# Tokens scattered to fixed regions of a table, tiles loaded by register address, results scattered to token order

## The edit

`x_table` has a region of 1024 rows for each expert (17,408 rows of 130 words with the padding, 9.05 MB). It is filled with an empty row near the start of the program. VectorE now routes in three parts (tiles 0 to 3, 4 and 5, 6 and 7); the first part moves into the attention loop. The count matmuls start from a constant that adds the expert's region, so the count is the row in the table, and GpSimd scatters each token's row (with its number and its second slot in two further words) there, twice. `places`, `begun`, the inverting matmuls and `rows_i` go. SyncE loads each tile of 128 rows at an address read into a register. GpSimd computes each row's destination from the two further words and scatters the result of every tile to `y_table` in token order; after the last, four plain loads bring all results back. Around the linear attention some work changes its order.

```diff
+ROW = C + 2
+ROWS = E2 * TOK + (TILES - E2 - TOK // P + 1) * P
...
 @block.sync
+            sp.wait_ge(s["warm_ready"], 2)
+            sp.dma_start(x_table.rearrange("(p n r) c -> p n (r c)", p=P, r=8),
+                         empty.rearrange("p (o c) -> p o c", o=1).to_broadcast([P, ROWS // P // 8, 8 * ROW]))\
+                .then_inc(s["table_ready"], 16)
             sp.wait_ge(s["x2_ready"], 2)
             load_experts(0, slice(0, 5))
...
-            store_tokens(1)
-            for m in range(ROUNDS):
-                n = min(2, TILES - 2 * m)
-                sp.wait_ge(s["y_ready"], DONE["y_ready"] + m + 1)
-                sp.dma_start(y_rows[2 * m * P:(2 * m + n) * P].rearrange("(t p) c -> p t c", t=n),
-                             ys[:, m % 4, 0:n * P].rearrange("p (t c) -> p t c", t=n)).then_inc(y_stored[m % 4], 16)
+            sp.wait_ge(s["at_ready"], DONE["at_ready"] + 1)
+            sp.wait_ge(s["x_put"], 2 * NT * 16)
+            for j in range(TILES):
+                if j >= GATHERS:
+                    sp.wait_ge(s["xg_T"], DONE["xg_T"] + TURN_OF[j - GATHERS] + 1)
+                    sp.wait_ge(s["dst_ready"], TURN_OF[j - GATHERS] + 1)
+                first = sp.value_load(at_i[0:1, j:j + 1], min_val=0, max_val=ROWS - P)
+                sp.dma_start(xg[:, j % GATHERS, :], x_table[bass.ds(first, P), :]).then_inc(xg_in[TURN_OF[j] % 5], 16)
+            for k in range(4):
+                sp.wait_ge(y_put[k], put(k, TILES))
+            for k in range(4):
+                sp.dma_start(yg[:, 2 * k:2 * k + 2, :, :],
+                             y_table.rearrange("(p t k) c -> p t k c", t=NT, k=2)[:, 2 * k:2 * k + 2, :, :])\
+                    .then_inc(y_back[k], 16)
...
 @block.tensor
+            def rank_first_part():
+                pe.wait_ge(s["sel_ready"], DONE["sel_ready"] + 1)
+                pe.wait_ge(s["xTu_ready"], 5)
+                add_region(5, RANK_COL)
+                for t in range(3):
+                    count_before(t, 5, RANK_COL + (t + 1) * E2, 3 - t)
+                count_upto(0, 4, 5, RANK_COL)
...
+                if p == 23:
+                    rank_first_part()
...
-            keep_clock(12, 4)
             pe.wait_ge(s["sel_ready"], DONE["sel_ready"] + 2)
-            rank_half(1, 2).then_inc(s["ranks_mm"], 1)
-            keep_clock(10, 4)
-            pe.wait_ge(s["starts_ready"], DONE["starts_ready"] + 1)
-            for hf in range(2):
-                pe.wait_ge(s["places_ready"], DONE["places_ready"] + hf + 1)
-                for k in range(2):
-                    for t in range(4 * hf, 4 * hf + 4):
-                        m = mm(ps[:, 3, 0:32], places[:, k * NT + t, :], begun[:, k * NT + t, :],
-                               start=(hf == 0 and k == 0 and t == 0), stop=(k == 1 and t == NT - 1))
-            m.then_inc(s["rows_mm"], 1)
-            keep_clock(15, 4)
+            count_before(4, 2, E2, 4)
+            count_before(5, 2, 2 * E2, 3)
+            count_upto(4, 6, 2, 0)
+            keep_clock(9, 4)
+            pe.wait_ge(s["sel_ready"], DONE["sel_ready"] + 3)
+            count_before(6, 2, 3 * E2, 2)
+            count_before(7, 2, 4 * E2, 1)
+            count_upto(6, 8, 2, 2 * E2)
+            keep_clock(32, 4)
...
-            turn_half(1, 1, tokens, "x2h_ready", DONE["x2h_ready"] + NT, "xh_T")
             turn_half(0, 5, lambda i: q3p[:, i, :], "q3_ready", 1, "q3T")
+            pe.wait_ge(s["ctx_ready"], DONE["ctx_ready"] + 1)
+            pe.wait_ge(s["q3T_ready"], 1)
+            turn_half(1, 5, tokens, "x2h_ready", DONE["x2h_ready"] + NT, "xh_T")
+            causal_scores(0)
             pe.wait_ge(s["xT_ready"], 4)
             project_in(1, 3, 1, "k3_mm")
...
-            pe.wait_ge(s["k3T_ready"], 1)
-            pe.wait_ge(s["ctx_ready"], DONE["ctx_ready"] + 1)
-            causal_scores(0)
...
 @block.scalar
+            act.wait_ge(s["table_ready"], 16)
             for j, bank in enumerate((4, 3, 4)):
                 query_stack(0, j, bank)
...
 @block.gpsimd
-            for j in range(TILES):
-                if j >= GATHERS:
-                    pool.wait_ge(s["xg_T"], DONE["xg_T"] + TURN_OF[j - GATHERS] + 1)
-                g.indirect_dma_start(out=xg[:, j % GATHERS, :], out_offset=None, in_=x_rows,
-                                     in_offset=bass.IndirectOffsetOnAxis(ap=rows_i[:, j:j + 1], axis=0))\
-                    .then_inc(xg_in[TURN_OF[j] % 5], 16)
...
-            for t in range(NT):
-                for k in range(2):
-                    g.indirect_dma_start(out=yg[:, k, t, :], out_offset=None, in_=y_rows,
-                                         in_offset=bass.IndirectOffsetOnAxis(ap=slot_i[:, k * NT + t:k * NT + t + 1], axis=0))\
-                        .then_inc(yg_in[t], 16)
+            def scatter_tokens(n, tiles):
+                pool.wait_ge(s["slots_ready"], n + 1)
+                for t in tiles:
+                    for k in range(2):
+                        g.indirect_dma_start(out=x_table, out_offset=bass.IndirectOffsetOnAxis(ap=slot_of[:, k, t:t + 1], axis=0),
+                                             in_=rows_out[:, t, :], in_offset=None).then_inc(s["x_put"], 16)
+
+            pool.wait_ge(s["table_ready"], 16)
+            scatter_tokens(0, range(0, 4))
+            scatter_tokens(1, range(4, 6))
+            scatter_tokens(2, range(6, 8))
+
+            def destinations(n):
+                pool.wait_ge(xg_in[n % 5], gathered(n))
+                for j in range(*TURNS[n]):
+                    m = g.tensor_scalar(dst[:, j:j + 1], xg[:, j % GATHERS, C + 1:C + 2], own[:, j:j + 1],
+                                        xg[:, j % GATHERS, C:C + 1], ALU.is_equal, ALU.add)
+                m.then_inc(s["dst_ready"], 1)
+
+            for n in range(4):
+                destinations(n)
+            for m in range(ROUNDS):
+                pool.wait_ge(s["y_ready"], DONE["y_ready"] + m + 1)
+                pool.wait_ge(s["dst_ready"], TURN_OF[min(2 * m + 1, TILES - 1)] + 1)
+                for j in range(2 * m, min(2 * m + 2, TILES)):
+                    g.indirect_dma_start(out=y_table, out_offset=bass.IndirectOffsetOnAxis(ap=dst[:, j:j + 1], axis=0),
+                                         in_=ys[:, m % 4, j % 2 * P:(j % 2 + 1) * P], in_offset=None,
+                                         bounds_check=2 * TOK - 1, oob_is_err=False).then_inc(y_put[m % 4], 16)
+                if m + 4 < len(TURNS):
+                    destinations(m + 4)
...
 @block.vector
+            def slots_of(n, bank, at_):
+                ts = PARTS[n]
+                n_t = ts.stop - ts.start
+                dve.wait_ge(s["ranks_mm"], DONE["ranks_mm"] + n + 1)
...
+                link(v.tensor_tensor(picked[:, :, ts, :], rt[:, 1:3, ts, :], counted, ALU.mult))
+                link(v.tensor_reduce(slot[:, :, ts], picked[:, :, ts, :], AX.X, ALU.add))
+                v.tensor_copy(slot_i[:, :].rearrange("p (k t) -> p k t", k=2)[:, :, ts], slot[:, :, ts])
+                v.tensor_copy(rows_out[:, ts, C + 1], slot[:, 1, ts]).then_inc(s["slots_ready"], 1)
...
-            ranks(0, 0)
-            find_places(0)
-            for step in second_half[0:3]:
-                step()
+            next_part[1]()
+            next_part[2]()
             choose(1)
-            ranks(1, 2)
-            slots_begin(2)
-            slots_end()
-            find_places(1)
-            rows_of_slots()
+            last_part[0]()
+            slots_of(1, 2, 0)
+            last_part[1]()
+            last_part[2]()
+            choose(2)
+            slots_of(2, 2, 2 * E2)
+            tiles_of_experts(2)
+            tiles_at()
             experts_of_tiles()
...
+            for e in range(12, E2):
+                low_weights(e)
             low_gathered(0)
             for j in range(TILES):
                 multiply2(j)
-                if 2 <= j < 6:
-                    low_weights(10 + j)
```

More of the change, by code:

```diff
@@ L122, in hybrid_kernel @@
         gathered = lambda n: 16 * sum(end - first for first, end in TURNS[n % 5:n + 1:5])
-        y_stored = [*x_loaded, s["pack_a_in"], s["pack_b_in"]]
+        y_put = [ctx.enter_context(nc.semaphore(f"y_put{k}")) for k in range(4)]
+        y_back = [*x_loaded, s["pack_a_in"], s["pack_b_in"]]
+        put = lambda k, tiles: 16 * sum(1 for j in range(tiles) if j // 2 % 4 == k)
         w3_in = w2_in[0:2]
-        yg_in = [ctx.enter_context(nc.semaphore(f"yg_in{k}")) for k in range(NT)]
-        x_rows = nc.dram_tensor("x_rows", (TOK, C), F32, kind="Internal").ap()
-        y_rows = nc.dram_tensor("y_rows", (TILES * P, C), F32, kind="Internal").ap()
+        x_table = nc.dram_tensor("x_table", (ROWS, ROW), F32, kind="Internal").ap()
+        y_table = nc.dram_tensor("y_table", (2 * TOK, C), F32, kind="Internal").ap()
         ps = ctx.enter_context(nc.psum_tensor("ps", [P, 8, BANK], F32))
@@ L272, in hybrid_kernel @@
         first_of = sb("first_of", [P, E2])
```

(105 more changed lines are left out.)

118 lines of the change are left out of this document (53 added, 65 removed).

## What the kernel has to compute

```python
router_logits = x @ router_w.T
top_vals, top_idx = jax.lax.top_k(router_logits, 2)
weights = softmax(top_vals)
for each expert e:                      # 16 experts
    hid = silu(x @ gate_w[e]) * (x @ up_w[e])
    out += combine[:, e, None] * (hid @ down_w[e])
```

## The kernel as it stood

| what | before |
|---|---|
| time, median of 3 runs | 373.01 us (372.17 to 373.35) |
| the profiled execution: time, span | 373.94 us, 372.0 us |
| PE, DVE, ACT, POOL busy | 89%, 66%, 49%, 44% |
| routing, from the last normalised token tile to the first expert matmul | 140.8 to 162.9 us |
| expert stage (31 tiles) | 162.9 to 217.6 us |
| from there to the last transposes ahead of the causal scores | 217.6 to 250.8 us |
| 31 gathers from `x_rows` on POOL | 979 ns each, issue to landing 3.0 us |
| 16 gathers from `y_rows` on POOL | 944 ns each, issue to landing 2.5 us |
| 15 stores to `y_rows`, 128 KB each, by the SyncE queue | 2.6 us to landing |
| 2 stores to `x_rows`, 256 KB each, by the SyncE queue | 2.4 us to landing |
| 4 expert loads of 1536 KB by the SyncE queue | 6.5 us to landing |

### One profiled run, no edit

The page is one execution under the profiler, slowest core; times in us unless marked ns, Lnnn a source line. Parts: engine busy times, 40 slices in busy tenths (PEclk is TensorE's granted clock), DMA queues, the critical chain, the costliest instruction groups (busy, mean ns, idle before and its releaser), DMA issues.

```text
span 372.0 us, 5560 instructions
## 1 busy us (share of the span) xinstructions
PE 331.7 (89%) x1720; PEld 231.2 (62%) x1733; DVE 245.1 (66%) x615; ACT 180.9 (49%) x455; POOL 164.1 (44%) x169
## 2 busy tenths in 40 slices
PE   6989978899999968678999995679999889999995
PEld 2464234477777844436878751457778757877773
DVE  2465687565778887728777734577757797566562
ACT  1262344596677653214545421347832646654562
POOL 9600000899146000077762037731441364996554
PEclk9999999999999996789999998989999989999999
DMA  6000006021220130012468144100000400000000
GB/s 218 18 0 3 0 1 213 0 62 67 76 98 0 42 157 31 0 46 48 100 72 86 43 114 163 49 8 2 3 0 0 171 0 0 3 0 1 2 28 28
DMA packets 10587, 18.14 MB, mean 49 GB/s; under 512 B 1232, under 2 KB 6224, under 8 KB 10432
## 3 DMA queue, kind: packets, MB, share of 16 engines
q1 hardware_dynamic: 9056, 14.71, 11.8%
q0 software_dynamic: 1504, 3.08, 5.6%
HBM read 14.71 MB, written 3.08 MB: 48 GB/s over the span
## 4 chain that ended last, share of the span: by engine, by line
PE 69%; DVE 15%; ACT 5%; issue 4%; POOL 3%; DMA 3%; POOLq 0%; SPq 0%; DVEq 0%; ACTq 0%
PE ps L564 5%; PE ps L374 4%; PE ps L663 4%; PE ps L860 4%; PE ps L849 4%; PE ps L665 4%; PE ps L537 4%; PE ps L664 4%; PE ps L554 3%; PE ps L765 3%; POOL area L1441 3%; PE ps L789 2%; PE ps L674 2%; PE ps L767 2%; PE ps L766 2%
## 5 line engine op out<-in xcount | busy, mean ns | idle before, releaser
L1403 POOL TENSOR_TENSOR hid_lo<-area_s,hid_hi 128x512 fp32r<-128x512 f32 x32 | 41.3, 1291 | 27.7 <-ACT hid_hi L1198 27.7
L1432 POOL DMA_INDIRECT area_s<-x_rows,rows_i x31 | 30.3, 979 | 50.5 <-DVE rows_i L1864 39.8
L374 PE MATMUL ps<-warm,ones_bf 128*128 128x512 bf16 x156 | 47.2, 451 | 6.0 <-DVE mv L1981 4.1
L1996 DVE TENSOR_TENSOR area_s<-ps,area_s 128x512 f32<-128x512 f32 x32 | 22.1, 691 | 21.1 <-ACT area_s L1191 17.5
L374 PEld LDWEIGHTS ps<-warm,ones_bf 128*128 128x128 bf16 x164 | 17.6, 114 | 28.3 <-issue 11.9
L1191 ACT ACTIVATE area_s<-ps 128x512 f32<-128x512 f32 x32 | 19.1, 597 | 25.1 <-PE ps L665 25.0
L663 PE MATMUL ps<-x_hi,w_hi 128*128 128x512 f32 x64 | 29.0, 453 | 1.8 <-DVE area_s L2001 1.8
L1676 DVE TENSOR_REDUCE m<-ps 128x2 f32<-128x512 f32 x24 | 16.5, 689 | 15.6 <-PE ps L537 15.4
L564 PE MATMUL ps<-area_c,area_s 128*128 128x96 f32 x192 | 26.3, 280 | 0.2 <-ACT area_s L1077 0.2
L564 PEld LDWEIGHTS ps<-area_c,area_s 128*128 128x128 f32 x192 | 23.7, 191 | 2.8 <-ACT area_s L1077 0.5
L665 PE MATMUL ps<-x_hi,w_lo 128*128 128x512 f32 x64 | 25.4, 397 | 0.0
(11 more groups left out here) (324 smaller groups left out, 845.1 us busy)
## 6 DMA issues: line engine op xcount, KB each, us to landing
w_raw<-experts_in SPq DMA_DIRECT2D x4, 1536.0 KB, 6.5
w_raw<-experts_in SPq DMA_DIRECT2D x1, 1920.0 KB, 7.4
y_rows<-area_s SPq DMA_DIRECT2D x15, 128.0 KB, 2.6
pack<-pack_in SPq DMA_DIRECT2D x1, 1370.5 KB, 8.9
w_raw<-experts_in SPq DMA_DIRECT2D x1, 1152.0 KB, 5.4
x<-x_in SPq DMA_DIRECT2D x2, 256.0 KB, 2.7
x_rows<-xh SPq DMA_DIRECT2D x2, 256.0 KB, 2.4
out<-x SPq DMA_DIRECT2D x2, 256.0 KB, 2.1
```

Source lines behind the costliest of these rows:

```text
L374: mm(ps[:, bank, :], ones_bf[:, :], warm[:, :], start=True, stop=True)
L1403: g.tensor_tensor(hid_lo[:, u, :], hid3[:, u, :], hid_hi[:, u, :].bitcast(F32), ALU.subtract).then_inc(s["hid_split"], 1)
L1432: g.indirect_dma_start(out=xg[:, j % GATHERS, :], out_offset=None, in_=x_rows, in_offset=bass.IndirectOffsetOnAxis(ap=rows_i[:, j:j + 1], ...
L1996: v.tensor_tensor(sil3[:, u, :], ps[:, 6 + k % 2, :], sil3[:, u, :], ALU.mult).then_inc(s["scaled"], 1)
```

## Expected

The prediction took the kernel to be bound by a serial chain, then TensorE, then a serial chain again. Its terms, -1 - 1.5 + 0.5 - 1.5 = -3.5 us, gave 369.5 us, range 364 to 378.

## Timing with the edit

The edit cost 1.6% of the run time.

| what | before | after |
|---|---|---|
| time, median of 4 runs each | 372.66 us (372.17 to 373.35) | 378.73 us (376.90 to 380.01) |
| ratio | | 1.0158, 95% interval 1.0112 to 1.0204 |
| profiled execution: time, span | 373.94, 372.0 us | 380.01, 378.2 us |

A forecast was written before the change was run, and what follows sets the result against it.

The forecast's parts named there:

- the way to the other side: Expert stage: bounds-checked scatters cost GpSimd 1.7 us or more, so it paces the stage; about 379 us; chance of slower 0.26.
- Routing and start: Before the expert stage: routing without one-hot matrices puts the first transpose near 160.7 instead of 161.75 us, 1 us saved.
- The first tiles of the expert stage: First 12.7 us of the expert stage: weight splitting moved ahead and loads off GpSimd give back 1.5 us.
- The steady state stays TensorE's: Expert stage: a pair of tiles takes TensorE 3.3 us, GpSimd's two scatters with destinations about 2.9.
- The last scatter lands 7.3 us after the last result: Expert stage's end: with 2.7 us load back, 1.5 us later than before, but first half normalised only 0.5 us later.
- The new order around the linear attention: Around the linear attention: first causal scores go ahead of 2.84 us of projections, worth 1.5 us.
- The table's fill takes 38 us: From the program's start: filling 9.05 MB at the expert loads' rate ends before the wait near 62 us.

## Looking back

### Why the prediction was wrong

The kernel took 378.7 us against 372.7 before (ratio 1.0158, interval 1.0112 to 1.0204); 369.5 us, with a range of 364 to 378, had been forecast. The main cause is that GpSimd got the destinations of the rows as well as the result scatters: with nothing changed but those 31 small operations moved to VectorE, the ratio was 0.9984 (0.9936 to 1.0032), so they account for 1.7%, about 6.5 us. That is shown: the two intervals lie apart. The prediction had named the mechanism, a GpSimd that paces the stage and ends late, only as the way to the other side, priced at 379 us, and tied it to scatters of 1.7 us or more. It came with scatters of the usual 1.28 us.

Point by point:

- *Routing and start, 1 us saved: near.* The first expert matmul started at 161.25 us instead of 162.86, 1.6 us earlier. The last of 16 scatters was issued at 154.41 us and had landed at 157.1, against 154 and 157 forecast; the first transpose started at 160.0, against 160.7 (the terms named, 157 and 1 and 2.4, give 160.4; register load and load took 1.0 and 1.8). The first of the scatters came only at 134.9 us, so that all 16 ran as one row of 1.3 us each.
- *The first tiles of the expert stage, 1.5 us saved: missed.* TensorE was busy for 12.5 of 13.8 us instead of 9.9 of 12.7, but at a granted clock of 0.78 instead of 1.00, after 5.74 us with nothing to do ahead of the first transpose. The eleventh tile's gate matmul started at 179.44 us instead of 180.42: nothing was added to the head start of 1.6 us, and 1.0 of it was left.
- *The steady state stays TensorE's, at 3.3 us a pair beside 2.9 of GpSimd with the destinations: this is the step that failed.* Two scatters and two destinations took GpSimd 3.27 us: 1.28 twice and 0.72 for the two destinations. The 2.9, with scatters at 1.25, had left 0.4 us for the latter. The 3.3 was near: with GpSimd out of the way TensorE took 2.97 us a pair over the first tiles and 3.21 over the last eight pairs. So there was no slack between the two engines, and they were not independent: the load of a tile waited for the destination of the tile eight before it, and that stood behind scatters in GpSimd's order. SyncE waited 16.1 us for destinations, and from the 13th tile on a pair took 3.70 us. The gate matmuls of the last tile came 54.5 us after those of the first instead of 50.2. With the destinations ahead of the scatters on GpSimd it was 49.2 us, and the kernel took 1.0097 (1.0052 to 1.0142) of the time before; on VectorE 49.3 us.
- *The last scatter lands 7.3 us after the last result, the load back takes 2.7, so that the first combine is 1.5 us late and the first half normalised 0.5 us late: the backlog was near, the sum was not.* GpSimd finished issuing 7.3 us after the last result, its last transfer landed at 8.4, and the four loads of 256 KB took 3.6 to the first landing. From last result to first combine it was 12.1 us instead of 8.7, 3.5 more, not 1.5. The tiles coming all at once gave 2.0 us of that back, so that from the last result to the first half normalised it was 18.5 us instead of 17.0, 1.5 more, not 0.5. By the Trainium skill, DMA: Bandwidth & Descriptors, section "Anatomy of one DMA — SWDGE (gpsimd) path", one transfer of 256 KB issued by GpSimd would take an estimated 2.0 + 0.6 = 2.6 us. Here four at once, from SyncE's queue, took 3.6 to the first, and the measurement decides.
- *The new order around the linear attention is worth 1.5 us: missed.* From the first half normalised to the end it took 138.7 us instead of 136.6, 2.1 more and not 1.5 less. The first scores came ahead of the projections, but the projections then followed in a stretch that TensorE fills anyway. And TensorE had stood idle for 2.3 us ahead of the transposes before the scores, and its granted clock was 0.50, the lower of its two levels (1.2 GHz), from 253 to 259 us: four score matmuls took 3.65 us and the projections 3.61 instead of 2.84. With the old order put back the kernel took 1.0102 (1.0059 to 1.0145) of the time before. An order worth 1.5 us would have given 1.020, so it was not worth that. Whether it costs some 2 us is not shown: the intervals overlap, and where the clock stayed at 1.00 through the scores, in one execution with the new order, this stretch took 136.6 us as before.
- *The table's fill takes 38 us and ends before anybody waits: right in effect.* It took 28.9 us, from 5 us on, and cost nothing that the traces show: up to the last normalised token tile the two kernels agree within 0.5 us.

The differences by single edits (6.5 us with the destinations on VectorE, 2.1 us with the old order, the latter not clear of the noise) add up to more than the loss of 5.9. A kernel with both was not run. What is not settled: with the results stored in tile order and gathered by GpSimd at the end, as before the change, but tokens scattered, the first combine came at 222.6 us, 4.5 us ahead of the kernel before, and still the kernel took 1.0077 (1.0046 to 1.0108). Behind the combine it took 149.5 us instead of 145.0, 3.3 of the difference while VectorE masked the scores (31.4 us instead of 28.1), a stretch that was 28.1 us again with the old order and the shorter rows of keep-clock matmuls. So the traces point to the new order for most of it, but no run shows it; the lower clock there (0.74 instead of 0.87) was not tried apart.

### What to carry to other kernels

Add up what a helper engine has to do for one step of a steady loop, small operations at their measured price, and set it against the bottleneck engine's pace: here 3.27 us stood against 3.21, where 2.9 against 3.3 had been counted on, most of the error in two small operations (0.72 us, not 0.4). Then ask which of its operations free a buffer or allow a load: those must not stand behind work that can wait, and a chain load, compute, scatter, destination, next load turned two engines with nearly equal pace into a loop of 3.70 us a pair, slower than either. Work moved from ahead of a stretch that one engine fills into that stretch is not saved.

### What the runs showed of the hardware

- A transfer whose address comes from a register kept SyncE's queue for 1.14 us each, of which 0.33 us is the transfer's own issue. With 31 of them in an expert stage TensorE waited for no load behind the first tiles, once the destinations were on VectorE; with 62 they set the pace of the late tiles (387.3 us).
- An indirect scatter to HBM costs GpSimd nearly what a gather costs: 1021 ns on average with a bounds check and 1020 ns without, beside 979 ns; issue to landing 2.4 us beside 3.0.
- A `tensor_scalar` on 128x1 takes 367 ns on GpSimd and 265 ns on VectorE. The first also stood in a row of dependent work; the second was hidden in VectorE's free time.
- One fill of 8840 KB from SBUF to HBM took 28.9 us, 313 GB/s, during the first convolutions, without moving them.
